# A decoder layer on one core: token tiles of 128 over the batches' ends in place of one tile of 112 per batch

## What was changed

The residual, both norms, their turnings and Wo's products work on flat tiles of 128 tokens. X is [128, 7, 512]. Per-batch work (attention, keys, values) stays as it is. A flat tile's projection needs the last batch that reaches into it (`last_batch`). The turned first norm is stored in halves of 448 tokens, so tile 3 is copied in two pieces (`PIECES`); likewise `t_parts`, which works on the second half alone, now begins with half of tile 3. The steps m = 6 and m = 7 have no projection any more.

```diff
-BIAS_STEPS = (2, 6, 10, 11, 14, 15, 18, 19)
+BIAS_STEPS = (2, 6, 10, 11, 14, 15, 18)
...
-STEPS += [(None, ("o", 0)), (None, ("o", 1))] + [(("t2", b - 2), ("o", b)) for b in range(2, 7)] + [(("t2", 5), None)]
+STEPS += [(None, ("o", 0)), (None, ("o", 1))] + [(("t2", j - 2), ("o", j)) for j in range(2, NT - 1)]
+STEPS += [(("t2", NT - 3), None), (("t2", NT - 2), None)]
...
-UNITS += [("pv", N - 1), ("t2", 6), ("o", 7), ("lg", 0), ("t2", 7), ("lg", 1), ("tl",)]
+UNITS += [("pv", N - 1), ("o", NT - 1), ("lg", 0), ("t2", NT - 1), ("lg", 1), ("tl",)]
...
+PIECES = [(0, 0, P, 0), (1, 0, P, P), (2, 0, P, 2 * P), (3, 0, HALF - 3 * P, 3 * P)]
+PIECES += [(3, HALF - 3 * P, P, 0)] + [(j, 0, P, j * P - HALF) for j in range(4, NT)]
+def last_batch(j):
+    return (P * j + P - 1) // S
...
-        X = at("X", A6, [S, B, D])
+        X = at("X", A6, [P, NT, D])
...
-            def broadcast(b):
-                if b >= 4:
-                    pe.wait_ge(x1_done, b - 3)
-                pe.matmul(ps[0:S, b % 4, :], sel[:, b, :], o4_hi[:, :], start=True, stop=False)
-                pe.matmul(ps[0:S, b % 4, :], sel[:, b, :], o4_lo[:, :], start=False, stop=True).then_inc(broadcast_mm, 1)
+            def broadcast(j):
+                if j >= 4:
+                    pe.wait_ge(x1_done, j - 3)
+                rows = sel[:].rearrange("p b s -> p (b s)")[:, j * P:(j + 1) * P]
+                pe.matmul(ps[:, j % 4, :], rows, o4_hi[:, :], start=True, stop=False)
+                pe.matmul(ps[:, j % 4, :], rows, o4_lo[:, :], start=False, stop=True).then_inc(broadcast_mm, 1)
...
-                    mm = mm3(pe, ps[0:S, o, :], ot_hi[b % 2][:, k, :], ot_lo[b % 2][:, k, :],
+                    mm = mm3(pe, ps[:, o, :], ot_hi[b % 2][:, k, :], ot_lo[b % 2][:, k, :],
                              wo_hi[:, k, :], wo_lo[:, k, :], k == 0, k == C - 1)
...
             first_product(0, 0, 0, True)
-            turn_x2(6)
             first_product(0, 0, 1, True)
-            project_out(7)
+            project_out(NT - 1)
             logits(0)
             first_product(0, 0, 2, False)
-            turn_x2(7)
+            turn_x2(NT - 1)
...
             def split_o(b):
-                until_read(act, ("pv", 4 * b + 3))
+                until_read(act, ("pv", 4 * last_batch(b) + 3))
...
-                hi(ot_hi[b % 2][:, :, :], QF[:, :, b * S:(b + 1) * S]).then_inc(ot_hi_done, 1)
+                hi(ot_hi[b % 2][:, :, :], QF[:, :, b * P:(b + 1) * P]).then_inc(ot_hi_done, 1)
...
-            def t_parts(b):
-                u, s = ("t2", b), slice((b - 4) * S, (b - 3) * S)
-                p = in4(ps[:, bank(u), 0:C * S])
+            def t_parts(j):
+                u, t0 = ("t2", j), max(HALF, j * P)
+                s, t = slice(t0 - HALF, j * P + P - HALF), slice(t0, j * P + P)
+                p = in4(ps[:, bank(u), :])[:, :, t0 - j * P:P]
...
-                if 2 <= m < 6:
+                if 2 <= m < 5:
                     xt_rest(m - 2)
                 turned(n)
-                if m >= 6:
+                if m >= 5:
                     t_parts(m - 2)
-                if m >= 1:
+                if 1 <= m < NT:
                     x2_sums(m - 1)
```

More of the change, by code:

```diff
@@ L128, in decoder @@
         itemp = at("itemp", 1376, [P, 1])
-        stats = at("stats", 1536, [S, B, 6])
-        mv = at("mv", 1728, [S, B, 2])
-        lnx, lnr0, lna, rstd = (at(n, 1792 + 32 * i, [S, B]) for i, n in enumerate(("lnx", "lnr0", "lna", "rstd")))
+        stats = at("stats", 1536, [P, NT, 6])
+        mv = at("mv", 1728, [P, NT, 2])
+        lnx, lnr0, lna, rstd = (at(n, 1792 + 32 * i, [P, NT]) for i, n in enumerate(("lnx", "lnr0", "lna", "rstd")))
         meanT = at("meanT", 1952, [P, C, B])
@@ L136, in decoder @@
         nmax, psums, prec = (at(n, 4544 + 128 * i, [S, G, R, 2]) for i, n in enumerate(("nmax", "psums", "prec")))
-        nmr = at("nmr", 4928, [S, B])
+        nmr = at("nmr", 4928, [P, NT])
         tril = at("tril", 5056, [P, E, E])
@@ L177, in decoder @@
         o4_lo = at("o4_lo", A2 + 14080, [P, D], F32R)
-        eye = at("eye", A5, [S, B, HD])
-        rmask = at("rmask", A5 + 1024, [S, B, HD])
+        eye = at("eye", A5, [P, NT, HD])
+        rmask = at("rmask", A5 + 1024, [P, NT, HD])
         vrep = at("vrep", A5 + 2048, [P, G, HD])
         txsq = at("txsq", A2 + 16128, [P, TB, TXT])
-        ob_sb = at("ob_sb", 2496, [S, D])
+        ob_sb = at("ob_sb", 2496, [P, D])
         wq_hi, wq_lo, wq_raw = zip(pair("wq0", A4 + 6016, [P, C - 1, D]), pair("wq1", A7 + 73728, [P, 1, D]))
         xt1_hi, xt1_lo = (at(f"xt1_{n}", A4 + 18304 + 7168 * i, [P, C, HALF], F32R) for i, n in enumerate(("hi", "lo")))
-        xn1 = [at(f"xn1_{i}", A4 + 2048 * i, [S, D]) for i in range(2)]
+        xn1 = [at(f"xn1_{i}", A4 + 2048 * i, [P, D]) for i in range(2)]
         qsq, qsum = ([at(f"{n}{h}", o + 1792 * i, [P, HALF]) for h, o in enumerate((A2 + 12032, A7 + 73728))]
@@ L198, in decoder @@
         xt_hi, xt_lo = (at(f"xt_{n}", A7 + 16384 + 14336 * i, [P, C, NTOK], F32R) for i, n in enumerate(("hi", "lo")))
-        ot_hi, ot_lo, _ = zip(*(pair(f"ot{i}", A7 + 45056 + 3584 * i, [P, C, S]) for i in range(2)))
-        xn2 = [at(f"xn2_{i}", A7 + 52224 + 2048 * i, [S, D]) for i in range(2)]
+        ot_hi, ot_lo, _ = zip(*(pair(f"ot{i}", A7 + 45056 + 4096 * i, [P, C, P]) for i in range(2)))
+        xn2 = [at(f"xn2_{i}", A7 + o, [P, D]) for i, o in enumerate((53248, 75264))]
         wr_hi, wr_lo, _ = pair("wr", A7 + 72704, [P, C, WRP])
@@ L345, in h_count @@
             return (8 + 4 * (e - 1) if e else 0) + n
-        n_acc = 1 + sum(1 for i in range(1, NTOK) if i % S == 0 or i % P == 0)
         block = ctx.enter_context(nc.Block())
@@ L356, in _ @@
             sp.dma_start(txt_raw[1][:], ctx_txt[1]).then_inc(d_txt[1], 16)
-            sp.dma_start(X[:], x.rearrange("b q d -> q b d")).then_inc(d_x, 16)
+            sp.dma_start(X[:], x.rearrange("(t p) d -> p t d", p=P)).then_inc(d_x, 16)
             sp.dma_start(wki_raw[:], wkiT).then_inc(d_wki, 16)
@@ L407, in _ @@
             sp.wait_ge(fill_mm, AT["pv", N - 1] + 1)
[L408 to L418, removed]
+            for j in range(NT):
+                until_read(sp, ("o", j))
+                sp.dma_start(acc[:, j, :], X[:, j, :]).then_inc(d_acc, 16)
+            sp.wait_ge(d_acc, 16 * NT)
+            sp.wait_ge(xn2_done, NT)
             load_w(1, 0)
@@ L513, in _ @@
             pe.wait_ge(const_ones, 1)
[L515 to L520, removed]
+            for j in range(NT):
+                rows = slice(HD * (j % 4), HD * (j % 4) + HD)
+                pe.matmul(ps[rows, 0, :], rmask[:, j, :], X[:, j, :], start=(j < 4), stop=(j + 4 >= NT))
+            for j in range(NT):
+                rows = slice(HD * (j % 4), HD * (j % 4) + HD)
+                mm = pe.matmul(ps[rows, 1, 0:1], rmask[:, j, :], mv[:, j, 0:1], start=(j < 4), stop=(j + 4 >= NT))
             mm.then_inc(sums_mm, 1)
@@ L551, in _ @@
             values(0, 0)
-            for b in range(4, B):
-                broadcast(b)
+            for j in range(4, NT):
+                broadcast(j)
             values(0, 1)
@@ L557, in _, with transpose_x1 @@
             last_values()
[L560 to L564, removed]
+            def transpose_x1(j):
+                pe.wait_ge(xn1_done, j + 1)
+                if j < 4:
+                    pe.wait_ge(x1_done, NT)
                 else:
-                    pe.wait_ge(xt1_lo_done, b - 3)
+                    pe.wait_ge(xt1_lo_done, j - 3)
                 for c in range(C):
-                    mm = pe.transpose(ps[:, b % 4, c * S:(c + 1) * S], xn1[b % 2][:, c * P:(c + 1) * P], ident[0:S, 0:S])
+                    mm = pe.transpose(ps[:, j % 4, c * P:(c + 1) * P], xn1[j % 2][:, c * P:(c + 1) * P], ident[:, :])
                 mm.then_inc(t1_mm, 1)
@@ L596, in _ @@
                 queries(0, c)
-                transpose_x1(4 + c)
+                if 4 + c < NT:
+                    transpose_x1(4 + c)
             values(1, 0)
@@ L661, in turn_x2 @@
                 for c in range(C):
-                    mm = pe.transpose(ps[:, o, c * S:(c + 1) * S], xn2[b % 2][:, c * P:(c + 1) * P], ident[0:S, 0:S])
+                    mm = pe.transpose(ps[:, o, c * P:(c + 1) * P], xn2[b % 2][:, c * P:(c + 1) * P], ident[:, :])
                 mm.then_inc(fill_mm, 1)
@@ L667, in logits @@
                 pe.wait_ge(wr_lo_done, 1)
-                for b in range(4 * h, 4 * h + 4):
-                    until_read(pe, ("t2", b))
+                for j in range(4 * h, min(4 * h + 4, NT)):
+                    until_read(pe, ("t2", j))
                 for k in range(C):
@@ L860, in keys_out @@
                     if b in (1, 2):
-                        act.wait_ge(broadcast_mm, B)
+                        act.wait_ge(broadcast_mm, NT)
                         act.wait_ge(txt_sum, 1)
@@ L897, in ln1_half, with xt1_out @@
             def ln1_half(h):
+                s = slice(4 * h, min(4 * h + 4, NT))
```

(93 more changed lines are left out.)

## The computation

```python
x = x + attn(layernorm(x), Wq, Wkv, Wo, bo)
x = x + xattn(layernorm(x), ctx, ...)       # 16 heads of 32, 257 image and 118 text keys per batch
x = x + ffn(layernorm(x), Wg, Wu, Wd, Wr)   # 8 experts
...
# xattn: q, k with rms_norm; softmax of each kind of key apart, per batch and head
out = (txt_x + img_x).reshape(B, L, DIM)
return linear(out, o_w, o_b)
# ffn
h = silu(x @ Wg[e]) * (x @ Wu[e]);  out = sum_e weights[t, e] * (h @ Wd[e])
```

## The kernel as it stood

| | |
|---|---|
| median of 3 runs | 770.7 us |
| the profiled execution | 770.44 us, span 768.4 us |
| TensorE (PE) busy | 747.4 us, 97% |
| VectorE (DVE) busy | 496.2 us, 65% |
| ScalarE (ACT) busy | 381.8 us, 50% |
| GpSimd (POOL) busy | 497.1 us, 65% |
| chain that ended last | PE 80%, DVE 10%, ACT 3% |
| granted TensorE clock | 1.00 |

### Profiler output for the unedited kernel

How to read it: one execution, slowest core, us unless ns; L and a number is a source line. 1 busy time by engine, 2 the same in 40 slices (tenths; PEclk the granted TensorE clock), 3 DMA queues, 4 the chain that set the end, 5 groups by cost and what they waited for, 6 DMA issues and landing times.

```text
span 768.4 us, 12409 instructions
## 1 busy us (share of the span) xinstructions
PE 747.4 (97%) x4631; PEld 628.8 (82%) x4631; DVE 496.2 (65%) x788; ACT 381.8 (50%) x960; POOL 497.1 (65%) x408
## 2 busy tenths in 40 slices
PE   5999999999999999999999999999999999999998
PEld 4879887777778766778889898898898898898986
DVE  3678666768777789758736646548348357366463
ACT  4633677778787789556233424334134233334220
POOL 2764358788888767619397956947857668659500
PEclk9999999999999999999999999999999999999999
DMA  9821011011010111170012122031111111111102
GB/s 284 303 75 42 1 42 42 2 42 43 2 43 1 57 56 56 39 220 4 1 55 59 52 88 77 1 110 56 52 59 55 55 55 56 55 60 50 55 1 96
DMA packets 21531, 48.09 MB, mean 63 GB/s; under 512 B 2032, under 2 KB 3568, under 8 KB 20960
## 3 DMA queue, kind: packets, MB, share of 16 engines
q1 hardware_dynamic: 21472, 47.31, 18.4%
HBM read 43.61 MB, written 1.84 MB: 59 GB/s over the span
## 4 chain that ended last, share of the span: by engine, by line
PE 80%; DVE 10%; ACT 3%; SPq 2%; issue 2%; DMA 2%; DVEq 0%; ACTq 0%
PE ps L307 24%; PE ps L309 22%; PE ps L308 22%; PE ps L629 4%; PE ps L612 3%; PE ps L645 2%; DVE tmp L1590 2%; DMA wv_raw<-in_wvT 2%; DVE blk L1595 2%; ACT prob L981 1%; SPq L362 1%; DVE h_lo L1223 1%; DVE u L1590 1%; SPq L361 1%; DVE nmax L1407 0%
## 5 line engine op out<-in xcount | busy, mean ns | idle before, releaser
L1813 POOL TENSOR_TENSOR prob<-prob,prec 112x1028 f32<-112x1028 f32 x64 | 91.4, 1450 | 33.3 <-DVE prec L1412 32.5
L1915 POOL TENSOR_TENSOR w_res<-w_raw,w_hi 128x512 fp32r<-128x512 f32 x56 | 90.7, 1631 | 32.1 <-ACT w_hi L842 31.5
L981 ACT ACTIVATE prob<-ps,nmax 112x257 f32<-112x257 f32 (+1 forms) x256 | 103.3, 431 | 14.7 <-DVE nmax L1407 14.4
L307 PE MATMUL ps<-ed_hi,h_hi 128*128 128x512 f32 x224 | 88.0, 393 | 1.1 <-DVE h_lo L1223 0.9
L1606 DVE SCALAR_TENSOR_TENSOR acc<-ps,wtok,acc 128x512 f32<-128x512 f32 x56 | 41.7, 748 | 72.8 <-PE ps L309 72.7
L308 PE MATMUL ps<-ed_lo,h_hi 128*128 128x512 f32 x224 | 87.2, 390 | 0.0
L309 PE MATMUL ps<-ed_hi,h_lo 128*128 128x512 f32 x224 | 87.2, 389 | 0.0
L308 PE MATMUL ps<-t_lo,w_hi 128*128 128x448 f32 x224 | 82.0, 366 | 0.0
L307 PE MATMUL ps<-t_hi,w_hi 128*128 128x448 f32 x224 | 81.9, 365 | 0.0
L1824 POOL TENSOR_TENSOR ed_lo<-ed_raw,ed_hi 128x512 fp32r<-128x512 f32 x32 | 40.8, 1306 | 53.4 <-ACT ed_hi L842 53.4
L1173 ACT ACTIVATE blk<-blk 128x896 f32<-128x896 f32 x28 | 26.7, 954 | 90.7 <-DVE blk L1590 90.7
(11 more groups left out here) (286 smaller groups left out, 2044.8 us busy)
## 6 DMA issues: line engine op xcount, KB each, us to landing
ed_raw<-in_wd SPq DMA_DIRECT2D x8, 1024.0 KB, 5.4
w_raw<-in_wg SPq DMA_DIRECT2D x7, 1024.0 KB, 5.5
w_raw<-in_wu SPq DMA_DIRECT2D x7, 1024.0 KB, 5.5
ctx_raw<-in_ctxT SPq DMA_DIRECT2D x8, 768.0 KB, 4.6
txt_raw<-in_ctx_txt SPq DMA_DIRECT2D x2, 944.0 KB, 6.8
X<-in_x SPq DMA_DIRECT2D x1, 1792.0 KB, 14.6
out<-acc SPq DMA_DIRECT2D x7, 256.0 KB, 2.0
wk_raw<-in_wkT SPq DMA_DIRECT2D x2, 512.0 KB, 5.4
```

The lines of the kernel that those rows point to most:

```text
L307: pe.matmul(o, wh, xh, start=first, stop=False)
L981: act.activation(prob[g][:, r, k0:k1], ps[0:S, r, k0:k1], ACT.Exp, bias=nmax[:, g, r, kind:kind + 1], accum_out=psums[:, g, r, kind:kind + ...
L1813: pool.tensor_tensor(p, p, prec[:, g, :, kind:kind + 1].to_broadcast([S, R, k1 - k0]), ALU.mult)\
L1915: pool.tensor_tensor(results[u][i], sources[u][i], f(w_hi[u][i][:]), ALU.subtract).then_inc(w_lo_done[u], 1)
```

## Expected

TensorE was taken to set most of the time, though not where most work goes: 770.7 - 2.0 - 0.7 + 0.5 = 768.5 us, or 768.2 with part of an uncounted 0.7 us; 8 times in 10 within 765.3 to 770.0.

## On the chip

The kernel needs nearly the same time, 0.23% more.

With the flat tiles the kernel takes 772.55 us (median of 20 runs, 771.18 to 774.33) against 770.74 us before (20 runs, 770.52 to 771.72): slower, by a ratio of 1.0023 with a 95% interval of 1.0016 to 1.0030. The profiled execution took 772.94 us, 0.4 us above the median.

What follows compares the result with a forecast made beforehand.

Steps and rivals of the forecast that it cites:

- TensorE arrives 2.8 us sooner and waits: I count nothing of this term.: Step m = 6, before turning tile 5: Wo's product of one tile goes, 2.8 us; counted as nothing, perhaps 0.7 us.
- a little longer: VectorE's pieces of tile 4, ahead of tile 5's norm statistics: kept by the change and slightly lengthened, no size given.
- the way to slower that the prediction named: VectorE's pieces begin a step earlier, later statistics; three turnings each wait 1.4 us more: 772.4 us; slower in all 0.07.
- The term "behind it": Between the two up products: old tile 6's turning (0.58 us) and the 1.4 us wait before it disappear, -2.0 us.
- ScalarE's larger copies: Copies grow from 448 to 512 elements, 0.55 to about 0.62 us, twice a step in four steps: +0.5 us.
- The early 0.7 us: Early in the kernel: a broadcast less saves two products, -0.5 us, and the means' sums -0.2 us.
- The 393 ns a product: Wo's products of 128x512 on TensorE: the groups were read as summing to about 393 ns each, overlapping.
- the pitch: Wo's products on TensorE follow one another every 0.23 us; twelve for a tile make 2.8 us.

## Afterwards

### Why the prediction was wrong

The forecast was 768.2 us, faster; measured was 772.55 us against 770.74 us, slower by 0.23%. The main cause is that the norm of tile 5 came 2.6 us late: TensorE waited 4.34 us for it in the last attention step, and behind the wait its granted clock stood at 0.50 for about 7 us. Two runs part the cost. Kept busy with 18 needless products in that wait, and with the norm no earlier, the kernel took 769.90 us: the clock alone costs 2.65 us and turns a small gain into a loss. With two of VectorE's subtractions moved behind the norm as well, and TensorE kept busy by 9, it took 766.53 us: the late norm costs 3.4 us more. In the kernel before, the same order of VectorE gains only 1.1 us, so some 2.3 us of it came with the change.

- "TensorE arrives 2.8 us sooner and waits: I count nothing of this term." That it waits was right. Without Wo's product in step m = 6 TensorE was ready to turn tile 5 1.1 us sooner; a late start (next point) used up the rest. What failed is the price of nothing. The wait was treated as at worst a lost gain, while here the clock of the work behind it was halved, for 2.65 us. In the profiled execution before, TensorE's waits of 0.57, 0.76 and 1.41 us around this place left the clock at 1.00. Yet in 5 of 40 further executions of the kernel before the mean clock was 0.995 to 0.997 and the time 771.73 to 773.51 us, so that kernel is not free of it either; where it fell in them no trace shows.
- The norm itself was taken to stay near its time, with VectorE's pieces of tile 4 "a little longer". It came 2.6 us later (xn at 323.71 us in place of 321.08). First, tile 3 now lies across the halves, so the pieces begin in step m = 5, the norm of tile 4 and the last exponentials behind it come late, and the next gate product starts at 312.72 us instead of 311.16: 1.6 us, of which 0.2 us lay there already. Secondly, the two SBUF subtractions of tile 4 held the chain from 318.08 to 321.42 us, 3.34 us, in place of 2.46 us (316.33 to 318.79). Both kernels do them while GpSimd is at work. Before, the wait was 0.57 us; TensorE's 1.1 us sooner and the norm's 2.6 us later make it 4.34. The early pieces are the way to slower that the prediction named, with 0.07 for slower in all. Its price, 772.4 us, lies near the measured time by luck: it was three waits of 1.4 us more, and what came was one wait of 4.34 us, a new one of 1.13 us, and a fall of the clock, which it did not have.
- The term "behind it", 2.0 us for a turning and its wait that go away between the up products, was right. From the turning of tile 5 to the last turning it is 17.1 us before, 17.7 us after, and 15.1 us after with TensorE kept busy: 2.0 us less where the clock stays, and the half clock takes 2.6 us.
- Of the small terms, ScalarE's larger copies were right: 0.60 us in place of 0.55 (0.62 was forecast), and from the turning of tile 0 to that of tile 3 it is 20.28 us in place of 19.93, 0.35 us in three steps where 0.5 us in four was forecast. The early 0.7 us can't be judged: tile 0 is turned at 285.92 us, at 286.04 us before, but at 284.83 to 286.87 us in the flat kernels, which differ only behind it. A gain that the sum did not have is the 0.5 us outside the span. The 393 ns a product was misread (411, 392 and 395 ns, mean 399); the sum uses the pitch instead.

What the flat tiles give where VectorE does not hold the norm: with the two subtractions after the norm's root and TensorE kept busy, the kernel took 766.53 us; with eight tiles and the same order, where TensorE did not wait for tile 5 and the clock stayed, 769.62 us. The difference is 3.1 us, where 2.5 us was forecast; 0.5 us of it lies outside the span. With that order but no added products the flat kernel took 766.55 us in mean in the four executions in which the clock stayed, and 769.30 us in the six in which it fell. With the order in step m = 5 alone it took 772.90 us: the wait stayed at 4.36 us and the clock fell in all six runs.

Why one subtraction took 3.00 us: it reads both operands from SBUF while GpSimd subtracts, and it takes 0.42 us where GpSimd is idle. With GpSimd held back it took 0.42 us, the norm's next three instructions took 3.45 us in its place, and the time stayed at 772.90 us. The Trainium skill, "SBUF — State Buffer", section "Who interferes with whom", states that a VectorE instruction with two SBUF inputs contends with a GpSimd instruction that reads SBUF, and that one with at most one SBUF input, outside the two-port modes, does not. The trace agrees: beside the same GpSimd work, the subtraction with one operand in PSUM took 0.41 us.

What stays open: when a wait of TensorE brings the clock down. With the order alone the clock fell in six of ten executions, and the one with a trace has a wait of 2.10 us; no run here varied the wait alone, and each kernel has the trace of one execution. Open too is why the earlier norm of the order in step m = 5 alone left nothing in the median.

### What to carry to other kernels

Before taking work off an engine that is nearly always busy, ask what the work covered: here Wo's product of one tile lay before a wait for a norm, and without it, and with the norm late, the wait grew from 0.57 to 4.34 us and cost the clock as well. When a retiling moves small work on a helper engine one step earlier, follow what queues behind it in program order on that engine, and let work that nobody waits for come after the norm that somebody does. A wait on TensorE that can't be removed can be filled with products that are not needed: 4.1 us of them made this kernel 2.65 us faster.

### What the runs showed of the hardware

- GpSimd's subtractions of 128x512 (1.2 to 1.5 us each) held up VectorE instructions of one element a partition too: 0.16 us became up to 1.23 us, and with GpSimd held back until then three in a row took 3.45 us. Each of the three ended 0.02 to 0.07 us behind an end of one of GpSimd's instructions, so what it cost went by GpSimd's instruction and not by its own size. A short chain of tiny instructions was as exposed here as one large one.
- Four of GpSimd's subtractions in a row held up one VectorE subtraction past the end of the next of them: that of 128x256 took 3.00, 3.01 and 3.06 us in three kernels, each time until about 0.28 us behind the last of the four, while in the kernel before those of 128x224 took 1.06 and 1.48 us and were done between them.
- The granted clock fell behind what TensorE had not done: 0.32 us busy of 4 us, then 0.50. One and the same code, with the two subtractions behind the norm's root, took 765.84 to 767.42 us in the four executions in which the mean clock was 0.999 or 1.000, and 768.08 to 770.27 us in the six in which it was 0.996.
